# Weight parts of an expert made in two units, and the last weighted outputs summed by PE

### Which function is being tuned?

```python
probs = jax.nn.softmax(x_flat @ Wr, axis=0)            # over the tokens
vals, idx = jax.lax.top_k(probs.T, C)                  # 1024 tokens of 2048 for each of 8 experts
selected = x_flat[idx]
h = gelu(einsum('ecd,edf->ecf', selected, W1) + b1[:, None, :], approximate=False)   # 128 -> 512
out_e = einsum('ecf,efd->ecd', h, W2) + b2[:, None, :]                               # 512 -> 128
weighted = vals[..., None] * out_e
output = zeros_like(x_flat).at[idx.reshape(-1)].add(weighted.reshape(-1, D))
# the layer's output: h + output
```

### What was edited?

Where the next expert's weights are not needed at once (experts 3 to 6), the high part of W1 is made in the unit after the old expert's last one, as before. The high part of W2 is made a unit later than that, after the third quarter's high hidden part, and no longer at the unit's end. GpSimd's subtraction follows each. The loads of W1 and W2 for experts 6 and 7 take other places in the queue. At the end, VectorE no longer adds the last unit's `part` to `acc`: PE multiplies `acc` and `part` by the identity, one after the other into the same PSUM tile, for the last two chunks.

```diff
@@ -285,6 +285,11 @@
 
         HELD_UNITS = HELD * PARTS
 
+
+        FREED = {UNIT_ORDER.index((e - 2, PARTS - 1)) + 1: e for e in range(2, EXPERTS)}
+        URGENT = {u: e for u, e in FREED.items() if UNIT_ORDER[u + 1] == (e, 0)}
+        EARLY = {u: e for u, e in FREED.items() if u not in URGENT}
+
         def held_at(u):
 
             return held[:, u // PARTS // 2, u // PARTS % 2, u % PARTS * UNIT:(u % PARTS + 1) * UNIT]
@@ -325,7 +330,7 @@
 
             for e in range(2):
                 load_weights(e, e)
-            for e in range(2, 7):
+            for e in range(2, 6):
 
                 sp.wait_ge(s["w2_split"], e - 1)
                 load_weights(e, e % 2)
@@ -338,11 +343,14 @@
             load_token_weights(1, HELD, 0)
             load_token_weights(0, 1, 1)
             load_token_weights(1, HELD + 1, 1)
-            sp.wait_ge(s["w2_split"], 6)
-            load_weights(7, 1)
+            sp.wait_ge(s["w2_split"], 5)
+            load_weights(6, 0)
             for par in range(2):
                 sp.wait_ge(s["held_added"], PARTS * (par + 1))
                 load_token_weights(0, 2 + par, par)
+                if par == 0:
+                    sp.wait_ge(s["w2_split"], 6)
+                    load_weights(7, 1)
                 sp.wait_ge(s["o_taken"], HELD_UNITS + PARTS * (par + 1))
                 load_token_weights(1, HELD + 2 + par, par)
             for c in range(CHUNKS):
@@ -622,23 +630,20 @@
                     hold(u - 1)
                 if u > 1:
                     high_hidden(u, 1)
-                e, c = UNIT_ORDER[u - 1]
-                change = e + 2 if c == PARTS - 1 and e + 2 < EXPERTS else None
-                urgent = change is not None and UNIT_ORDER[u + 1] == (change, 0)
-                if urgent:
-                    high_weights(change)
+                if u in URGENT:
+                    high_weights(URGENT[u])
                 gelu(u, 2)
                 high_hidden(u, 2)
                 if u == 1:
                     key_exp()
-                if urgent:
-                    high_weights_2(change)
-                elif change is not None:
-                    high_weights(change)
+                if u in URGENT:
+                    high_weights_2(URGENT[u])
+                elif u in EARLY:
+                    high_weights(EARLY[u])
+                elif u - 1 in EARLY:
+                    high_weights_2(EARLY[u - 1])
                 gelu(u, 3)
                 high_hidden(u, 3)
-                if change is not None and not urgent:
-                    high_weights_2(change)
 
 
         @block.vector
@@ -1026,14 +1031,10 @@
                     add_held(u - HELD_UNITS + 1)
 
             add_residual(1)
+            dve.wait_ge(s["acc_ready"], sums.n)
             for a in range(2):
                 dve.wait_ge(s["last_half"], a + 1)
-                t = slice(a * CHUNK, (a + 1) * CHUNK)
-                weigh_output(UNITS - 1, t).then_inc(link.sem, 1)
-                dve.wait_ge(link.sem, link.next())
-                dve.wait_ge(s["acc_ready"], sums.n)
-                V.tensor_tensor(acc[:, UNIT + t.start:UNIT + t.stop], acc[:, UNIT + t.start:UNIT + t.stop],
-                                part[:, t], ALU.add).then_inc(s["last_part"], 1)
+                weigh_output(UNITS - 1, slice(a * CHUNK, (a + 1) * CHUNK)).then_inc(s["last_part"], 1)
             add_residual(2)
             add_residual(3)
 
@@ -1347,9 +1348,14 @@
             to_rows(1)
             output(UNITS - 1, 3)
             pe.wait_ge(s["hid_ready"], UNITS * FT - 1)
+            pe.wait_ge(s["acc_ready"], 2 * HELD_UNITS - 4)
             for c in range(2, CHUNKS):
                 pe.wait_ge(s["last_part"], c - 1)
-                to_rows(c)
+                for t in range(4):
+                    mm(ps_final[c][:, half(t)], tokens(c, t), ident[:], start=True, stop=False)
+                    ins = mm(ps_final[c][:, half(t)], part[:, (c - 2) * CHUNK + t * P:(c - 2) * CHUNK + (t + 1) * P],
+                             ident[:], start=False, stop=True)
+                ins.then_inc(s["fin_mm"], 1)
 
 
 _INS = ("windows", "x_flat", "table", "gates", "byte_emb_t", "enc_byte_t", "enc_ngram_t", "b_enc",
```

### Where does the old version spend its time?

How to read it: one execution, slowest core, us unless ns; L and a number is a source line. 1 busy time by engine, 2 the same in 40 slices (tenths; PEclk the granted TensorE clock), 3 DMA queues, 4 the chain that set the end, 5 groups by cost and what they waited for, 6 DMA issues and landing times.

```text
span 349.5 us, 5047 instructions
## 1 busy us (share of the span) xinstructions
PE 293.3 (84%) x1781; PEld 229.0 (66%) x1781; DVE 240.1 (69%) x640; ACT 214.6 (61%) x285; POOL 123.4 (35%) x148
## 2 busy tenths in 40 slices
PE   0067667689778759869999999999999999999994
PEld 0066456567566547637688767877887787778872
DVE  5813336376737754575757888987667898898876
ACT  1223243435515333746798879888897887877770
POOL 7777777777777770000000213003021040400000
PEclk9998899989989996969999999999999999999999
DMA  6522211122212130020000020202565150300003
GB/s 135 174 53 53 54 45 49 50 55 53 55 52 54 48 79 26 3 61 2 0 2 0 1 60 2 60 2 62 212 276 164 44 214 2 120 1 0 2 27 93
DMA packets 13690, 21.35 MB, mean 61 GB/s; under 512 B 2849, under 2 KB 10018, under 8 KB 12578
## 3 DMA queue, kind: packets, MB, share of 16 engines
q1 hardware_dynamic: 10594, 14.74, 12.7%
q0 software_dynamic: 3072, 6.30, 7.1%
HBM read 19.92 MB, written 1.11 MB: 60 GB/s over the span
## 4 chain that ended last, share of the span: by engine, by line
PE 45%; POOL 27%; DVE 11%; issue 11%; ACT 3%; DMA 2%; ACTq 0%; DVEq 0%
POOL arena L388 27%; PE psum L1169 14%; PE psum L1171 13%; PE psum L1170 13%; DVE hid_lo L851 3%; DVE hits L892 3%; ACT hid_hi L579 1%; DMA arena<-in_table,index 1%; PE psum L1165 1%; DVE part L941 1%; DVE acc L955 1%; PE psum L1123 1%; DMA win_i<-in_windows 1%; DVE base L888 0%; PE psum L1149 0%
## 5 line engine op out<-in xcount | busy, mean ns | idle before, releaser
L388 POOL DMA_INDIRECT arena<-in_table,index x96 | 94.9, 988 | 29.7 <-issue 28.6
L851 DVE TENSOR_TENSOR hid_lo<-hid,hid_hi 128x1024 fp32r<-128x1024 f32 x64 | 80.4, 1259 | 18.5 <-ACT hid_hi L579 18.0
L571 ACT ACTIVATE hid<-psum,b 128x1024 f32<-128x1024 f32 x64 | 71.3, 1114 | 22.2 <-PE psum L1171 21.8
L579 ACT ACTIVATE hid_hi<-hid 128x1024 fp32r<-128x1024 f32 x64 | 67.9, 1060 | 1.7
L1169 PE MATMUL psum<-hid_hi,w_hi 128*128 128x512 f32 x128 | 52.1, 407 | 2.1 <-DVE hid_lo L851 1.1
L1169 PE MATMUL psum<-x_hi,w_hi 128*128 128x512 f32 x128 | 51.7, 404 | 0.0
L1170 PE MATMUL psum<-x_hi,w_lo 128*128 128x512 f32 x128 | 50.3, 393 | 0.0
L1171 PE MATMUL psum<-x_lo,w_hi 128*128 128x512 f32 x128 | 50.2, 392 | 0.0
L1171 PE MATMUL psum<-hid_lo,w_hi 128*128 128x512 f32 x128 | 50.1, 391 | 0.0
L1061 PE MATMUL psum<-arena 128*128 128x128 f32 x192 | 29.6, 305 | 24.4 <-DMA arena<-in_table,index 24.4
L1170 PE MATMUL psum<-hid_hi,w_lo 128*128 128x512 f32 x128 | 49.9, 390 | 0.0
(11 more groups left out here) (167 smaller groups left out, 407.0 us busy)
## 6 DMA issues: line engine op xcount, KB each, us to landing
w_bc<-weights_scratch SPq DMA_DIRECT2D x8, 1024.0 KB, 5.8
w_in<-in_w SPq DMA_DIRECT2D x16, 256.0 KB, 3.1
arena<-in_table,index POOLq DMA_INDIRECT x96, 2.6
out<-w_bc SPq DMA_DIRECT2D x4, 256.0 KB, 2.3
w_bc<-in_x_flat SPq DMA_DIRECT2D x1, 512.0 KB, 5.7
win_i<-in_windows SPq DMA_DIRECT2D x1, 64.0 KB, 2.0
encb<-in_enc_byte_t SPq DMA_DIRECT2D x1, 64.0 KB
encn<-in_enc_ngram_t SPq DMA_DIRECT2D x1, 64.0 KB
```

What stands on the lines that cost most here:

```text
L388: nc.gpsimd.indirect_dma_start(rows[:, n % 2, a * NG + k, :], None, table, bass.IndirectOffsetOnAxis(ap=index[:, n * HALVES + a, k:k + 1], ...
L571: nc.scalar.activation(hid[:, g % HID_SLOTS, :], ps_hid[g % 2], ACT.Gelu, bias=b1[:, UNIT_ORDER[u][0], f:f + 1]).then_inc(s["hid_ready"], 1)
L579: nc.scalar.activation(hid_hi[:, f, :], hid[:, g % HID_SLOTS, :], ACT.Copy)\
L851: V.tensor_tensor(hid_lo[:, f, :], hid[:, g % HID_SLOTS, :], hid_hi[:, f, :].bitcast(F32), ALU.subtract).then_inc(s["low_ready"], 1)
```

### How fast was the old version?

| | |
|---|---|
| median of 3 runs | 348.28 us (347.09 to 348.88) |
| the profiled execution | 351.28 us, its span 349.5 us |
| busy PE, VectorE, ScalarE, GpSimd | 293.3, 240.1, 214.6, 123.4 us |

### What did the forecast say?

TensorE was taken to set the pace of the expert stage, and the path through VectorE and PE the end; +0.9 us (end) - 0.1 us (weight parts) = +0.8 us on 348.28 gave 349.1 us, range 347.2 to 350.6 us.

### Faster or slower?

The kernel now needs 0.67% more time.

The changed kernel took 350.72 us (median of 20 runs, 348.02 to 354.35) against 348.51 us for the kernel before (20 runs, 345.85 to 352.48). The ratio is 1.0067, with a 95% interval of 1.0040 to 1.0093: slower by 1.4 to 3.2 us. The medians are of all 20 runs, while the ratio compares only the runs within 1.5% of the fastest of the same kernel.

What follows compares the result with a forecast made beforehand.

Steps and rivals of the forecast that it cites:

- The main cause: At the kernel's end, PE runs 16 fp32 matmuls instead of 8 transposes, outweighing VectorE's two dropped sums: end 0.9 us later.
- the size of the end: Last two chunks: PE ends at about 346.9 instead of 345.99, so the last residual comes 0.9 us later.
- 0.84 us from the first product to PE's first matmul: At the end: PE begins chunk 2 at 342.41 + 0.75, about 343.25 with the hand-over, once the first product is done.
- 3.7 us for the 16 matmuls: At the end, on PE: 16 fp32 matmuls for two chunks at 0.23 us each, 3.7 us.
- the move of the weight parts: Expert stage: at most 1.5 us of PE's waits could be given back; net claimed minus 0.1 us.
- The mechanism: Expert stage: GpSimd's second subtraction now runs beside VectorE's hid_lo and may add a wait of some 0.2 us.
- the gain beside it: Expert stage: the old PE wait on a weighted output, 0.4 us, may go.
- a loss of 0.2 us: Expert stage: possible added wait from GpSimd's second subtraction running beside VectorE's hid_lo, some 0.2 us.
- The later loads of weights: Expert stage: moved weight loads still come well ahead of their use; no cost was set for them.

### Why the forecast of 349.1 us was too low

The forecast was 0.8 us slower; the medians of the two kernels differ by 2.2 us (350.72 against 348.51), and their traces by 1.5 us. In the traces, lengths are counted from one PE transpose of the search's keys, before anything that the change moves. They go to the last residual, VectorE's final addition. "The first product" is VectorE's weighting of the first half of the last expert unit's outputs.

**The main cause was forecast, and it is shown.** The kernel became slower because, at the very end, PE adds the last weighted output to the sum by fp32 matmuls with the identity, with nothing left to run beside them. Taking VectorE's two sums away does let PE begin 0.90 us after the first product starts, in place of 1.63 us (344.04 - 342.41), as the timeline of the kernel before shows:

```profile
344.04 0.63 PE L1314 MATMUL psum<-ident,acc 128*128 128x128 f32 x4 [0.96 <-DVE acc L1035]
```

But PE then has 16 matmuls to run in place of 8 transposes: from 341.33 to 345.14 us, 3.81 us. With this end alone, and the weight parts and loads left where they were, the last residual came 1.21 us later in the trace, of the 1.51 us of the whole change; the kernel took 350.09 us against 348.96, a difference that the times alone do not establish (ratio 0.9998 to 1.0076). With the same hand-over from VectorE to PE but 8 transposes and no sum, the residuals were done 1.46 us earlier, counted from the first product, than in the kernel before.

**The step that failed first is the size of the end: 0.9 us forecast, 1.1 to 1.2 measured.** The forecast took 0.84 us from the first product to PE's first matmul and 3.7 us for the 16 matmuls. The trace has 0.90 and 3.81 us. The pace was right: a matmul on `acc` and one on `part` together take 0.44 to 0.45 us (341.85 to 342.29, 344.08 to 344.53), so 0.22 us each. What was left out is that the second matmul starts only 0.29 us after the first (341.33 to 341.62) and that the last one still takes 0.39 us to its end. VectorE's first product also begins 0.08 us later behind the last matmuls (0.27 us against 0.19).

**The step that failed in sign is the move of the weight parts: minus 0.1 us forecast, plus 0.26 to 0.3 measured.** The mechanism was named in the forecast, but taken to be smaller than the gain beside it. In the unit where GpSimd's second subtraction for expert 3 now stands, it overlaps VectorE's low parts of the hidden values (hid_lo): the pair takes 3.02 us in place of 2.52, and PE waits for it. From there on PE is 0.5 us later (in the next unit a matmul that waits for hid_lo in both kernels starts at 236.85 - 173.87 = 62.98 us, against 238.74 - 176.24 = 62.50 before). The forecast set a loss of 0.2 us. The list of waits shows one of 0.23 us there, but the starts of PE's matmuls, 0.23 us apart when nothing waits, slip by 0.50. Later the kernel gets back some 0.25 us. In the unit where both weight parts of expert 6 used to be made, an addition of VectorE that had run beside GpSimd is no longer held up. Timeline before, and then after:

```profile
284.09 2.11 POOL L417 TENSOR_TENSOR w_lo<-w_in,w_hi 128x512 fp32r<-128x512 f32 x1 [1.26 <-ACT w_hi L523]
284.97 2.31 DVE L974 TENSOR_TENSOR acc<-acc,arena 128x1024 f32<-128x1024 f32 x1
...
289.02 0.39 PE L1171 MATMUL psum<-x_lo,w_hi 128*128 128x512 f32 x1
289.76 0.47 PE L1169 MATMUL psum<-hid_hi,w_hi 128*128 128x512 f32 x1 [0.35 <-DVE part L941]
```

```profile
283.09 1.21 DVE L979 TENSOR_TENSOR acc<-acc,arena 128x1024 f32<-128x1024 f32 x1
...
287.18 0.39 PE L1172 MATMUL psum<-x_lo,w_hi 128*128 128x512 f32 x1
287.67 0.47 PE L1170 MATMUL psum<-hid_hi,w_hi 128*128 128x512 f32 x1
```

The wait of 0.4 us on the weighted output leaves the list, but PE's gap at this place only shrinks from 0.74 us (289.02 to 289.76) to 0.49 (287.18 to 287.67). So the gain is 0.25 us against a loss of 0.50. It repeats: from the key transpose to the first product it is 166.17 us before and 166.44 with the weight parts and loads moved alone; with the new end it is 166.26 and 166.28 in two traces with the old places, 166.56 with the new ones. With the weight parts and loads moved alone the last residual came 0.26 us later; the time, 348.71 us against 348.96, is too coarse to show it. The later loads of weights cost nothing that the traces show: no wait on a load stands among the waits of PE.

The Trainium skill, in GPSIMD Engine Reference, section 1 (Specifications), says that GpSimd's interfaces to SBUF are shared with VectorE, and that there is contention with VectorE's instructions that have two SBUF inputs. The trace agrees: the additions and hid_lo read two SBUF tensors, and such an addition took 2.31 us beside a subtraction of GpSimd, otherwise 1.21.

**What stays open.** Of the 1.6 us between the forecast of 349.1 and the measured 350.72, 0.2 us is the starting point (the kernel before took 348.28 us in its first three runs and 348.51 in 20), and 0.7 us are the two steps above. With their sizes the forecast's sum is +1.5 us, just inside the measured interval of 1.4 to 3.2 us; the medians say 2.2. The remaining 0.7 us was not found in a trace. The front of the program, which the change does not touch, ends between 171.5 and 176.2 us in five profiles, a spread that is larger than the whole effect. That the remainder is such a spread is a reading, not shown.

### What carries over to other kernels?

Work that is moved off an engine at the end of a kernel is worth only what the engine that takes it up leaves of it: price the new instructions one after another, with the start and the last one's end, before counting the freed ones as gain. Where a sum on PE replaces a transpose (0.11 us here) by two fp32 matmuls (0.22 us each), it is four times the time on that path. A GpSimd operation on SBUF is put where VectorE has slack, not only where its result is needed in time. A listed wait is not yet its price: here one of 0.23 us cost 0.50, and removing one of 0.4 us gave back 0.25; the distance between the starts of PE's matmuls shows what is lost.

### What did the runs show of the hardware?

- A transpose of 128 fp32 columns goes through PE at 0.11 us (four in 0.44 us in the chain of the kernel before), an fp32 matmul of the same shape, in two records, at 0.22 us: a factor of 2, each with its own weight load and at a granted clock of 1.00. The Trainium skill, in TensorE: Matmul & The Clock Gate, section Terms, gives the transpose mode as 4 times faster for FP32; here the measurement decides.
- VectorE's additions of 128x1024 with two SBUF inputs took 1.21 us alone. One took 2.31 us when a GpSimd subtraction of 2.11 us had begun 0.88 us earlier (284.09 against 284.97). Of the rest of GpSimd's instruction, 284.09 + 2.11 - 284.97 = 1.23 us, almost all, 1.10 us, was added to VectorE's.
